# P V in quarters of 256 queries instead of tiles of 128, and the order of ScalarE's exponential and attention copy

### What is the reference?

```python
def _layer(x, ...):                         # twice, x is 4 x 1024 x 128, NH = 2 heads of 64
    xl = _ln(x, ln1_g, ln1_b)
    ...                                     # q, k with rotary factors, v
    probs = softmax(einsum('bqhd,bkhd->bhqk', q, k))
    att = einsum('bhqk,bkhd->bqhd', probs, v)
    x = x + att @ wo
    xl2 = _ln(x, ln2_g, ln2_b)
    hid = xl2 @ w1 + b1
    return x + (hid * sigmoid(1.702 * hid)) @ w2
x = layernorm(x + layers(x))
x = layernorm(x + experts(x))
```

### What was edited?

P V is done once per quarter, that is two query tiles (256 queries), with 256 columns a product, in units 4, 8 and 12 and in unit 0 of the next block, instead of once per tile in every even unit. The copy of the attention rows is one of 128x256 instead of two of 128x128. In units 1, 5, 9 and 13 ScalarE takes the exponential of the next unit first, then the copy of the attention rows, then both copies of transposes; before it took the attention rows, the first copy of transposes, the exponential and the second copy. The numbers of the bank fills follow.

```diff
-BLOCK_FILLS = 2 * UNITS + TILES
+QUARTERS = 4
+BLOCK_FILLS = 2 * UNITS + QUARTERS
...
-            def attend(n, par, t):
+            def attend(n, par, q):
...
-                        last = nc.tensor.matmul(pvbank(k)[h * DH:(h + 1) * DH, 0:P], v[par][:, kt, h * DH:(h + 1) * DH],
-                                                ptile(n, t)[:, h, kt, :], start=kt == 0, stop=kt == TILES - 1)
+                        last = nc.tensor.matmul(pvbank(k)[h * DH:(h + 1) * DH, 0:2 * P], v[par][:, kt, h * DH:(h + 1) * DH],
+                                                pt[q % 2][:, :, h, kt, :], start=kt == 0, stop=kt == TILES - 1)
...
-                    if u >= 2 and u % 2 == 0:
-                        attend(n, par, u // 2 - 1)
+                    if u >= 4 and u % 4 == 0:
+                        attend(n, par, u // 4 - 1)
                     elif u == 0 and has_c:
-                        attend(n - 1, 1 - par, TILES - 1)
+                        attend(n - 1, 1 - par, QUARTERS - 1)
...
-            def copy_attention(n, t):
+            def copy_attention(n, q):
...
-                nc.scalar.copy(att[:, t * P:(t + 1) * P], pvbank(o_fill(n, t))[:, 0:P]).then_inc(pv_drained, 1)
+                nc.scalar.copy(att[:, 2 * q * P:2 * (q + 1) * P], pvbank(o_fill(n, q))[:, 0:2 * P]).then_inc(pv_drained, 1)
...
                 for u in range(UNITS):
-                    if u >= 3 and u % 2 == 1:
-                        copy_attention(n, u // 2 - 1)
-                    elif u == 1 and has_c:
-                        copy_attention(n - 1, TILES - 1)
+                    if u % 4 == 1 and (u > 1 or has_c):
+                        exps(n, par, u + 1)
+                        copy_attention(n if u > 1 else n - 1, (u // 4 - 1) % QUARTERS)
                     copy_probs(n, u, 0)
                     if u == N2 and has_c:
                         norm2_full(n - 1, 1)
-                    if u + 1 < UNITS:
+                    if u % 4 == 1 and (u > 1 or has_c):
+                        pass
+                    elif u + 1 < UNITS:
                         exps(n, par, u + 1)
```

More of the change, by code:

```diff
@@ L68, with o_fill @@
 ROUTES = 8
-PV_TILES = BLOCKS * TILES
+QUARTERS = 4
 PV_BUFS = 4
-BLOCK_FILLS = 2 * UNITS + TILES
+BLOCK_FILLS = 2 * UNITS + QUARTERS
 def t_fill(n, u, half):
-    return BLOCK_FILLS * n + 2 * u + half + (u + 1) // 2 - (1 if (n, u) > (0, 0) else 0)
-def o_fill(n, t):
-    return BLOCK_FILLS * BLOCKS - 1 if n * TILES + t == PV_TILES - 1 else BLOCK_FILLS * n + 5 * (t + 1) + 1
+    return BLOCK_FILLS * n + 2 * u + half + (u + 3) // 4 - (1 if (n, u) > (0, 0) else 0)
+def o_fill(n, q):
+    return BLOCK_FILLS * BLOCKS - 1 if (n, q) == (BLOCKS - 1, QUARTERS - 1) else BLOCK_FILLS * n + 9 * q + 10
 def program(nc, x_in, a_w, wo_w, c_w, tables, ident_in, iota_in, moe_w13, moe_w2, moe_w2s, gate_wt, gate_b, out):
@@ L350, in transpose_probs @@
                 last.then_inc(pv_filled, 1)
-            def attend(n, par, t):
-                k = o_fill(n, t)
-                pe.wait_ge(pv_drained, max(k - 1, t_fill(n, 2 * t + 1, 1) + 1))
-                if t == 0:
+            def attend(n, par, q):
+                k = o_fill(n, q)
+                pe.wait_ge(pv_drained, max(k - 1, t_fill(n, 4 * q + 3, 1) + 1))
+                if q == 0:
                     pe.wait_ge(proj_drained, A_FILLS * (n + 1))
@@ L391, in stage_c @@
                 if kind == "wo":
-                    pe.wait_ge(pv_drained, o_fill(n, 4 * half + 3) + 1)
+                    pe.wait_ge(pv_drained, o_fill(n, 2 * half + 1) + 1)
                     pe.wait_ge(wo_loaded, 16 * (n // BATCH + 1))
@@ L506, in down @@
                 if p == 0:
-                    pe.wait_ge(pv_drained, o_fill(BLOCKS - 1, TILES - 1) + 1)
+                    pe.wait_ge(pv_drained, o_fill(BLOCKS - 1, QUARTERS - 1) + 1)
                     after(pe, yt_done, g)
@@ L548, in _ @@
             gate_up(0, 0, 0)
-            attend(BLOCKS - 1, (BLOCKS - 1) % 2, TILES - 1)
+            attend(BLOCKS - 1, (BLOCKS - 1) % 2, QUARTERS - 1)
             for g in range(MTILES):
@@ L572, in exps @@
                                      accum_out=rowsum[:, par, u:u + 1]).then_inc(exp_done, 1)
-            def copy_attention(n, t):
-                act.wait_ge(pv_filled, o_fill(n, t) + 1)
-                after(act, mlp_filled, C_FILLS * (n - 1) + C_IDX["wo", t // 4, 0] + 1)
-                nc.scalar.copy(att[:, t * P:(t + 1) * P], pvbank(o_fill(n, t))[:, 0:P]).then_inc(pv_drained, 1)
+            def copy_attention(n, q):
+                act.wait_ge(pv_filled, o_fill(n, q) + 1)
+                after(act, mlp_filled, C_FILLS * (n - 1) + C_IDX["wo", q // 2, 0] + 1)
+                nc.scalar.copy(att[:, 2 * q * P:2 * (q + 1) * P], pvbank(o_fill(n, q))[:, 0:2 * P]).then_inc(pv_drained, 1)
             def norm1(n, half):
@@ L716, in _ @@
                     if g == 0 and p == 0:
-                        copy_attention(BLOCKS - 1, TILES - 1)
+                        copy_attention(BLOCKS - 1, QUARTERS - 1)
                     if p == 1 and g > 0:
@@ L774, in v_out @@
                 if n >= 2:
-                    dve.wait_ge(pv_filled, o_fill(n - 2, TILES - 1) + 1)
+                    dve.wait_ge(pv_filled, o_fill(n - 2, QUARTERS - 1) + 1)
                 nc.vector.tensor_tensor(v[par][:, half * HT:(half + 1) * HT, :], abank(n, 2 + QK + half)[:].rearrange("p (t c) -> p t c", c=D),
```

### What did one profiled run look like?

The page is one execution under the profiler, slowest core; times in us unless marked ns, Lnnn a source line. Parts: engine busy times, 40 slices in busy tenths (PEclk is TensorE's granted clock), DMA queues, the critical chain, the costliest instruction groups (busy, mean ns, idle before and its releaser), DMA issues.

```text
span 780.4 us, 14979 instructions
## 1 busy us (share of the span) xinstructions
PE 737.0 (94%) x5600; PEld 583.3 (75%) x5600; DVE 524.9 (67%) x1295; ACT 503.2 (64%) x966; POOL 71.9 (9%) x134
## 2 busy tenths in 40 slices
PE   5499999999999999999999999989999999999995
PEld 3377778887887788788778878868776776666663
DVE  4357576676658676664966666587559869877775
ACT  2377676869778785977787597669735554444432
POOL 1010110100001010000001000011001111010001
PEclk9699999999999999999999999999999999999998
DMA  4904202400510240052024004400052353444550
GB/s 124 278 8 113 51 1 55 109 1 2 141 37 2 55 108 5 2 123 68 2 55 108 1 3 105 138 16 14 1 110 53 72 137 82 103 97 116 123 123 28
DMA packets 29208, 54.09 MB, mean 69 GB/s; under 512 B 4176, under 2 KB 4816, under 8 KB 29008
## 3 DMA queue, kind: packets, MB, share of 16 engines
q1 hardware_dynamic: 29136, 53.13, 27.9%
HBM read 25.59 MB, written 2.36 MB: 36 GB/s over the span
## 4 chain that ended last, share of the span: by engine, by line
PE 82%; ACT 6%; DVE 5%; issue 3%; DMA 1%; POOL 1%; SPq 0%; DVEq 0%; POOLq 0%; ACTq 0%
PE sc L337 13%; PE sc L489 11%; PE mcb L420 8%; PE ob L349 7%; PE tb L360 7%; PE ob L513 7%; PE tb L349 7%; PE ob L360 6%; PE mcb L414 5%; PE mab L381 3%; ACT prob L571 3%; PE mcb L402 2%; PE mab L385 1%; PE mcb L407 1%; ACT pt L563 1%
## 5 line engine op out<-in xcount | busy, mean ns | idle before, releaser
L737 DVE TENSOR_REDUCE nmax<-sc 128x1 f32<-128x1024 f32 x128 | 156.0, 1219 | 127.9 <-PE sc L337 127.5
L337 PE MATMUL sc<-kst,qst 128*128 128x512 f32 x512 | 153.0, 422 | 9.4 <-DMA qst<-parts 9.4
L571 ACT ACTIVATE prob<-sc,nmax 128x1024 f32<-128x1024 f32 x128 | 144.5, 1129 | 18.7 <-DVE nmax L737 18.7
L563 ACT COPY pt<-ob 128x512 f32<-128x512 f32 x128 | 76.1, 594 | 63.4 <-PE ob L349 62.7
L489 PE MATMUL sc<-kst,qst 128*128 128x512 f32 x256 | 104.6, 490 | 0.0
L337 PEld LDWEIGHTS sc<-kst,qst 128*128 128x128 f32 x512 | 88.6, 193 | 21.3 <-DMA qst<-parts 9.6
L349 PE MATMUL ob<-ident,prob 128*128 128x128 f32 x512 | 79.9, 279 | 8.5 <-ACT att L577 4.7
L563 ACT COPY pt<-tb 128x512 f32<-128x512 f32 x128 | 75.8, 592 | 15.9 <-PE tb L349 15.9
L349 PE MATMUL tb<-ident,prob 128*128 128x128 f32 x512 | 81.1, 281 | 4.5 <-ACT pt L563 2.4
L489 PEld LDWEIGHTS sc<-kst,qst 128*128 128x128 f32 x256 | 48.0, 188 | 35.2 <-issue 29.5
L349 PEld LDWEIGHTS ob<-ident,prob 128*128 128x128 f32 x512 | 57.4, 142 | 21.6 <-ACT prob L571 8.0
(11 more groups left out here) (121 smaller groups left out, 1067.8 us busy)
## 6 DMA issues: line engine op xcount, KB each, us to landing
qst<-parts SPq DMA_DIRECT2D x64, 256.0 KB, 4.7
kst<-parts SPq DMA_DIRECT2D x64, 128.0 KB, 2.4
wb<-wrow SPq DMA_DIRECT2D x32, 256.0 KB, 4.8
prob<-wrow SPq DMA_DIRECT2D x32, 256.0 KB, 6.6
xn<-x_in SPq DMA_DIRECT2D x8, 256.0 KB, 6.1
out<-pt SPq DMA_DIRECT2D x8, 256.0 KB, 6.8
x<-x_in SPq DMA_DIRECT2D x3, 512.0 KB, 5.6
cw<-c_w SPq DMA_DIRECT2D x2, 515.0 KB, 4.9
```

What stands on the lines that cost most here:

```text
L337: last = nc.tensor.matmul(sc[h][:, kh * HALF:(kh + 1) * HALF], qst[par][h][:, low, qt * P:(qt + 1) * P], kst[par][h][:, kh * HALF:(kh + 1) ...
L563: nc.scalar.copy(ptile(n, u // HEADS)[:, h, 4 * fill:4 * fill + 4, :], pvbank(k)[:].rearrange("p (k c) -> p k c", c=P)).then_inc(pv_draine ...
L571: nc.scalar.activation(prob[h][:], sc[h][:], ACT.Exp, bias=nmax[:, u % 4:u % 4 + 1], accum_out=rowsum[:, par, u:u + 1]).then_inc(exp_done, 1)
L737: nc.vector.tensor_reduce(nmax[:, u % 4:u % 4 + 1], sc[h][:], AX.X, ALU.max, negate=True).then_inc(max_done, 1)
```

### How long did it take before?

| | |
|---|---|
| time, median of 3 (lowest, highest) | 781.73 us (780.0, 783.12) |
| the profiled execution: its time, its span | 782.19 us, 780.4 us |
| mean granted TensorE clock | 0.985 |
| TensorE matmul busy | 737.0 us, 94% of the span |
| VectorE busy | 524.9 us, 67% |
| ScalarE busy | 503.2 us, 64% |
| P V matmuls (L360), two banks | 2048 records, 63.0 + 63.0 us |
| transposes of probabilities (L349), two banks | 1024 records, 79.9 + 81.1 us |
| copy of the attention rows (L577) | 64 of 128x128 |
| chain that ended last: PE, ACT, DVE | 82%, 6%, 5% |

### What did the forecast say?

The prediction took TensorE to bound the kernel in the attention blocks. From 782 us it took 5 us for fixed burst cost and 5 us for shorter stalls, added 1 us for VectorE's queue: 773 us, range 764 to 781 us.

### Faster or slower?

Change in run time: +2.2%.

The changed kernel takes 799.28 us (median of 4) against 781.66 us (median of 4): the ratio is 1.0223, with a 95% interval of 1.0209 to 1.0237. It is 17.6 us slower where 9 us faster was predicted.

What follows compares the result with a forecast made beforehand.

Steps and rivals of the forecast that it cites:

- TensorE is what bounds the kernel: In the attention blocks TensorE, busy almost without a break, sets the time; gains need less work or fewer breaks there.
- The fixed part of each burst: P V bursts: about 0.15 us of each is fixed cost, and 32 of 64 bursts go, gaining 5 us.
- The shorter stall behind a burst: Second group of transposes after P V: 0.1 to 0.2 us less waiting each, 32 times, gaining 5 us more.
- VectorE's queue behind the missing burst of unit 2: Units 2 to 5: row maxima wait between residual adds, so unit 5 can't start much earlier; costs 1 us in all.
- The strongest way to the other side: Three burstless units leave TensorE waiting, 2 us a block over 8 blocks, giving 788 us; slower by over 0.5%: 0.11.

### Why was the prediction wrong?

The main cause is that the P V bursts (the matmuls of one tile or quarter by V, in a row) were taken out of stretches that don't get shorter by as much, since the queues of VectorE and ScalarE hold TensorE there, and put where TensorE sets the pace and every microsecond is paid. A block has 16 units, numbered from 0, each one head of one tile of 128 queries. With ScalarE's order of before put back alone the changed kernel took 791.7 us against 781.9 before and 799.3 as changed: the placement costs 9.8 us and the order, by which ScalarE frees a shared PSUM bank later, 7.6 us. No run put the long bursts into other units, so what another placement would cost is not shown.

**"TensorE is what bounds the kernel", read from its waiting for little.** This is the step that failed. TensorE was busy 94% of the span, and in one block idle for 1.0 of 69.0 us, but it did not set the pace everywhere. With the old order put back, unit 0 and units 8 to 12 grew by 1.71 and 1.52 us, just as their bursts did, and units 5 to 7 shrank by 1.94 us with the burst of unit 6 gone. Units 1 to 4, however, became 0.60 us longer with 0.19 us less of bursts, and units 13 to 15 only 0.61 us shorter with 1.90 us less. With the bursts of units 2, 6 and 14 of the old kernel cut short instead, 24 bursts and 37 us of TensorE, it took 783.4 us against 781.9; with as many cut in units 8, 10 and 12 it took 761.8 us, 20 us less. Part of this is the cut itself: a cut burst still fills a bank which ScalarE has to copy out. A low idle time says that nothing is lost at the present arrangement, not that less work there would end sooner. The Trainium skill, "Perfetto Trace Analysis", section "Identifying the Most-Contended Engine", warns that the busy share of the matmuls is a poor measure of how close a kernel is to its limit; the trace agrees in that the share stayed high, 94% and then 92%, while the kernel lost 17.6 us.

**The fixed part of each burst, 0.15 us, 5 us in all.** Right: a long burst takes 3.61 us instead of 2 x 1.90, 0.19 us less for each of 32 pairs, 6 us. With products of 128 columns in the same long bursts the kernel took 801.2 us instead of 799.3, so the width is worth 2 us and does no harm.

**The shorter stall behind a burst, 5 us, with the early exponential ready.** Wrong in sign. The row it was read from, 0.65 us between the two groups of transposes, was that of one unit: behind the eight bursts of a block of before the distance was 0.44 to 0.50 us in six units, 0.65 in unit 7 and 1.25 in unit 5, 4.8 us together. With the long bursts and the old order it is 4.4 us together, so the 5 us would have been about 3; as changed it is 5.5 us, 1.95 of it in unit 5. There ScalarE comes late out of two normalizations, and the exponential of 1.08 us stands ahead of the copy which frees the bank: unit 5 lasts 4.51 us with the new order and 3.42 with the old one. In units 1, 9 and 13 the order makes no difference at all. Put alone into the old kernel, the order made it 32 us slower (814.0 us), and TensorE's waiting for the attention copy went from 4.7 to 33 us.

**VectorE's queue behind the missing burst of unit 2, 1 us in all.** The mechanism was right and its size wrong. The row maximum ahead of unit 5 comes 11.5 to 11.6 us after the start of unit 1 in the old kernel, in the changed one and in the one with the burst of unit 2 cut short, "whatever TensorE does". But this was put at 1 us for the whole kernel, and it costs 0.8 us in every block. A second such place, units 13 to 15, was not seen: without the burst of unit 14 TensorE waits there for an exponential and for VectorE's activation, and 1.3 us of the 1.9 us are lost. Together that is 2.1 us a block; less 0.8 us for the fixed parts a block is 1.3 us longer, 8 us in the six blocks that run alike, of 9.8 us in all. The last block and the start of the experts add 3.3 us, 1.7 of it the last burst, which is twice as long there; the first block takes off 1.3 us.

**The strongest way to the other side.** It named the imbalance of three units without a burst and charged 2 us a block, which came to 788 us together with gains of 10 us. That is what the placement cost, 2.1 us a block; the gains were 0.8 us a block, and the price of ScalarE's new order, 1.1 us a block, was not in it. It had been put down as the exception because TensorE was thought to be the bound.

The Trainium skill, "Perfetto Trace Analysis", section "Optimization Strategy", says that where the most-contended engine changes over time, interleaving the stretches may help. The runs fit this from the other side: the old kernel was interleaved, a burst every second unit, and taking some of that away cost 9.8 us.

### What carries over to other kernels?

Where one engine is never idle, ask what would happen if an instruction of it were cut: where its neighbour's queue takes up the same time, that instruction is free as it stands and dear elsewhere. A run that cuts it tests this, but the buffer that it fills has to go with it: here a burst cut short gave nothing in unit 6, and the same burst dropped with its bank gave all of its 1.9 us. Add up the work of each engine unit by unit, not over the kernel, before work is gathered into fewer and longer pieces. On an engine that runs late, put the instruction that hands back a shared buffer ahead of one that is only early.

### What did the runs show of the hardware?

The products of two heads of 64 columns each run side by side: in the kernel before, 32 records of 128 columns of P V are followed by the next group 1.90 us after their start, and 32 records of 128 columns with full 128-column weights (L420, the second product of the MLP) 3.58 to 3.68 us after theirs. The records of P V come in pairs that start 7 ns apart, one pair every 0.109 us, where those of L420 come singly every 0.112 us. The Trainium skill, "TensorEngine Tiling (Array Packing)", section "Key Properties", says that different tiles can load weights and multiply in parallel; the trace agrees, with 1.90 / 32 = 0.059 us a record against 3.68 / 32 = 0.115. What a burst costs beyond its columns is about 0.2 us once, however many products it has: 64 records of 128 columns took 3.64 us and 32 records of 256 took 3.61 us.
